# Sum of squares in the slot rounds: two products of rounded operands (head and tail) in place of one full-precision product

## What was changed

The added squares are rounded into a head (a copy to fp32r), and their difference from it is rounded into a tail. The full-precision product of ones with the added squares becomes two products of rounded operands that accumulate in the same bank. The head's stands where the full product stood; the tail's stands behind the four q tails. The matrix of ones is copied once into fp32r. On VectorE the three operations stand one behind the other, each waiting for the one before.

```diff
+        sq_head = sb("h_squares_head", [P, GT], F32R)
+        sq_tail = sb("h_squares_tail", [P, GT], F32R)
+        ones_r = sb("ones_rounded", [P, P], F32R)
...
-            def add_squares(count):
+            dve.tensor_copy(ones_r[:, :], w.ones[:, :]).then_inc(s_sa, 1)
+
+            def add_squares(count, n):
                 dve.wait_ge(s_sq, count)
                 dve.tensor_tensor(sqs[:, :], sq[:, 0], sq[:, 1], ALU.add).then_inc(s_sa, 1)
-            add_squares(KT)
+                dve.wait_ge(s_sa, 3 * n + 2)
+                dve.tensor_copy(sq_head[:, :], sqs[:, :]).then_inc(s_sa, 1)
+                dve.wait_ge(s_sa, 3 * n + 3)
+                dve.tensor_tensor(sq_tail[:, :], sqs[:, :], sq_head[:, :], ALU.subtract).then_inc(s_sa, 1)
+            add_squares(KT, 0)
...
                 if r:
-                    add_squares(2 * rd + KT)
+                    add_squares(2 * rd + KT, rd)
...
-                    add_squares(2 * rd + 2 * KT)
+                    add_squares(2 * rd + 2 * KT, rd + 1)
...
-                pe.wait_ge(s_sa, rd + 1)
+                pe.wait_ge(s_sa, 3 * rd + 3)
                 pe.wait_ge(prep.s_cte, 2 * (rd + 3))
-                pe.matmul(x_ps[:, 0, 0:GT], w.ones[:, :], sqs[:, :], start=True, stop=True).then_inc(s_ss, 1)
+                pe.matmul(x_ps[:, 0, 0:GT], ones_r[:, :], sq_head[:, :], start=True, stop=False)
                 pe.wait_ge(s_ht, 2 * rd + 2)
                 for bank, weights, tile in qs:
                     tails(bank, weights, tile, h_tail, True).then_inc(s_q, 1)
+                pe.wait_ge(s_sa, 3 * rd + 4)
+                pe.matmul(x_ps[:, 0, 0:GT], ones_r[:, :], sq_tail[:, :], start=False, stop=True).then_inc(s_ss, 1)
```

## The program it belongs to

```python
def rmsnorm(x, w, eps=EPS):
    return x * jax.lax.rsqrt(jnp.mean(x * x, axis=-1, keepdims=True) + eps) * w
...
for _ in range(NUM_ITERS):
    sn = rmsnorm(slots, slot_norm_w)
    q_proj = sn @ Wq.T
    scores = jnp.einsum('bkd,bmd->bkm', q_proj, k_proj) * SCALE
    attn = jax.nn.softmax(scores, axis=-2)
    attn = attn / (jnp.sum(attn, axis=-1, keepdims=True) + EPS)
    updates = jnp.einsum('bkm,bmd->bkd', attn, v_proj)
    slots = gru_cell(updates, slots, gru_wih, gru_whh, gru_bih, gru_bhh)
```

## The kernel as it stood

| | us |
|---|---|
| median of 3 runs | 824.59 |
| the runs | 824.52 to 826.96 |
| the profiled execution, its own time | 819.25 |
| span of its trace | 817.5 |
| TensorE matmul busy | 733.5 (90%) |
| VectorE busy | 555.9 (68%) |
| ScalarE busy | 447.4 (55%) |
| GpSimd busy | 266.9 (33%) |

### Profiler output for the unedited kernel

The page is one execution under the profiler, slowest core; times in us unless marked ns, Lnnn a source line. Parts: engine busy times, 40 slices in busy tenths (PEclk is TensorE's granted clock), DMA queues, the critical chain, the costliest instruction groups (busy, mean ns, idle before and its releaser), DMA issues. The chain is left out here.

```text
span 817.5 us, 15388 instructions
## 1 busy us (share of the span) xinstructions
PE 733.5 (90%) x5396; PEld 613.1 (75%) x5396; DVE 555.9 (68%) x1242; ACT 447.4 (55%) x1107; POOL 266.9 (33%) x287
## 2 busy tenths in 40 slices
PE   4689899999977789999999989999999965699995
PEld 3467677777755578988988978889888854588784
DVE  3357777777865747567567657567567685699973
ACT  1234444544543465675675655666675753577863
POOL 5222233334331631121121130221120211577764
PEclk9699999999999999999999999999999986899999
DMA  5599998988963330002000010002000000000000
GB/s 163 153 271 284 288 269 257 259 239 232 280 180 96 110 72 1 1 2 76 2 0 1 25 56 1 1 1 64 14 0 1 2 1 0 0 8 21 14 21 32
DMA packets 86684, 71.45 MB, mean 87 GB/s; under 512 B 27151, under 2 KB 80715, under 8 KB 86603
## 3 DMA queue, kind: packets, MB, share of 16 engines
q1 hardware_dynamic: 69307, 59.54, 25.8%
q10 hardware_dynamic: 17296, 10.88, 4.5%
HBM read 41.43 MB, written 28.97 MB: 86 GB/s over the span
## 5 line engine op out<-in xcount | busy, mean ns | idle before, releaser
L595 POOL TENSOR_TENSOR soft<-soft,neg_top 112x448 f32<-112x448 f32 x64 | 59.6, 932 | 143.8 <-DVE neg_top L624 143.8
L1157 POOL TENSOR_TENSOR h_tail<-x_T,h_head 128x448 fp32r<-128x448 f32 x24 | 37.0, 1560 | 203.0 <-DVE x_T L1331 162.2
L515 ACT COPY prob_T<-pt_ps 112x448 f32<-112x448 f32 x64 | 34.2, 534 | 63.2 <-PE pt_ps L444 63.2
L389 PE MATMUL log_ps<-rhs,lhs 128*112 128x112 f32 x512 | 62.3, 265 | 4.7 <-DMA lhs<-p2c_scratch 4.7
L389 PEld LDWEIGHTS log_ps<-rhs,lhs 128*112 128x112 f32 x512 | 56.0, 180 | 6.6 <-DMA lhs<-p2c_scratch 5.3
L610 DVE COPY p2c_staged<-rel_ps 112x896 f32<-112x896 f32 x32 | 34.9, 1091 | 26.8 <-PE rel_ps L368 20.6
L522 ACT ACTIVATE soft<-soft 112x448 f32<-112x448 f32 x64 | 37.0, 578 | 25.7 <-issue 23.6
L529 ACT COPY c2p_staged<-rel_ps 112x896 f32<-112x896 f32 x32 | 29.0, 906 | 31.5 <-PE rel_ps L368 31.5
L620 DVE TENSOR_TENSOR soft<-log_ps,c2p 112x448 f32<-112x448 f32 x64 | 39.4, 616 | 9.9 <-PE log_ps L389 9.9
L1907 PE MATMUL sums_ps<-wdn_T,hq_T 128*128 128x256 f32 x168 | 41.6, 389 | 3.3 <-ACT hq_T L1691 2.0
L444 PE MATMUL pt_ps<-ident,soft 112*112 112x112 f32 x256 | 38.2, 272 | 3.8 <-ACT soft L522 2.3
(11 more groups left out here) (263 smaller groups left out, 2110.5 us busy)
## 6 DMA issues: line engine op xcount, KB each, us to landing
p2c_scratch<-p2c_staged SPq DMA_DIRECT2D x32, 392.0 KB, 3.8
ctx_rows<-in_ctx_dram SPq DMA_DIRECT2D x5, 1500.0 KB
lhs<-p2c_scratch SPq DMA_DIRECT2D x32, 224.0 KB, 3.9
c2p_scratch<-c2p_staged ACTq DMA_DIRECT2D x32, 168.0 KB, 4.6
c2p<-c2p_scratch SPq DMA_DIRECT2D x32, 168.0 KB, 3.5
c2p_scratch<-c2p_staged ACTq DMA_DIRECT2D x32, 128.0 KB, 3.7
c2p<-c2p_scratch SPq DMA_DIRECT2D x32, 128.0 KB, 3.5
q_scratch<-qk_T SPq DMA_DIRECT2D x8, 448.0 KB, 4.9
```

The source lines that it names most:

```text
L389: mm = pe.matmul(log_ps[0:S, q, i * S:(i + 1) * S], lhs[:, d, 4 * q + i], rhs[:, d, 4 * q + i], start=True, stop=True)
L595: pool.tensor_tensor(t, t, neg_top[:, v % 3, quad(q)].unsqueeze(2).broadcast_to([S, 4, S]), ALU.add).then_inc(s_sub, 1)
L1157: pool.tensor_tensor(h_tail[:, k], h[:, k], h_head[:, k], ALU.subtract).then_inc(s_ht, 1)
```

## Expected

The prediction took the serial chain from the sum of squares to the scores as the bound at each round's head: 8 x 0.9 = 7.2 us plus about 0.5 gives +7.7, so 832 us, between 827 and 836.

## Timing with the edit

Change in run time: +2.6%.

| | before | after |
|---|---|---|
| median, us | 824.56 | 846.87 |
| the runs, us | 821.59 to 826.96 | 842.0 to 847.25 |
| ratio | 1 | 1.0264 (1.0229 to 1.0298) |
| profiled execution, its own time / span | 819.25 / 817.5 | 846.72 / 845.0 |

The account below looks back on a forecast made before the run.

Parts of the forecast that it names:

- the sum of +7.7 us: Whole kernel: +7.2 us in eight later rounds and about +0.5 in the four first rounds, giving 832 us; slower had chance 0.80.
- the logarithm would move behind the q tails: Later rounds: the tail product, behind four q tails, ends at about 514.1 instead of 513.06, moving the chain 1.05 us.
- +0.9: Each of eight later rounds: chain moves by 1.05 us, less 0.15 of slack; 7.2 us in all.
- +0.5 in all: Four first rounds of a group: at most +0.35 us each, with TensorE 0.6 us less loaded; about +0.5 together.
- The copy was taken at 0.38 us: Head of later rounds: copy of 0.38 us and subtraction of about 0.7 were to end near 513.1.
- VectorE and GpSimd might slow each other: Added VectorE work may slow GpSimd's subtraction a little; no size was given.
- the added VectorE work falls where VectorE waits for the scale: All rounds: VectorE's added 13 x 1.1 us was to fall into its wait for the scale.
- The short products did save a little: Later rounds: the matmul time saved was said to lie in TensorE's idle time; first rounds: TensorE 0.6 us less loaded.

## Looking back

### Why the prediction was wrong

The prediction said 832 us (827 to 836); measured were 846.87. The direction held, the sum of +7.7 us did not: it is +22.3.

Some words for what follows: each group of sequences goes through three rounds, and a later round is the second or third of them; the q tails are four products that TensorE makes from the tail of h; a round's length is taken from its logarithm of the sum of squares to the next.

**The main cause is the second product of the sum of squares, the tail product, which stands behind the four q tails and for which the logarithm now waits.** That the logarithm would move behind the q tails the prediction had right in kind. Ahead of the change the full-precision product ran while TensorE waited for GpSimd (from 512.05 to 513.06 us in one later round, with h's tail ready at 512.9), so making it shorter freed nothing there. Behind the change the sum is complete only after the four q tails, and the logarithm, the exponent, the scaling and the scores hang on it. With the tail product left out and all else kept, a later round took 31.52 us instead of 32.55, and the whole stretch of the rounds 381.2 instead of 392.0: 10.8 us, the largest share. In each of the eight later rounds that is 1.03 us, where the prediction had +0.9. For the first rounds of the four groups the prediction had +0.5 in all, net of the time that the short products save; the tail product alone cost 1.0 us in each of the two behind a third round within the loop body, 0.1 at the loop's second turn and 0.5 in the very first (there at a mean granted clock of 0.72 with it and 0.61 without), 2.6 us in all. How much of this is the tail product's place and how much that its operand is late no run separates.

**The copy was taken at 0.38 us, and it took 1.20.** This is the first step that failed: with it a later round became 1.7 us longer and not 0.9. The row it was priced from had a copy made while GpSimd was idle. In every later round the new copy is issued while GpSimd subtracts, and it ends 0.25 us behind it: issued at 527.28, with GpSimd's pair of subtractions running from 525.36 to 528.23, it ends at 528.48. With GpSimd's second subtraction held back the copy took 0.39 us. TensorE waits 1.52 us for it in the place where it waited 0.29 for the addition, and its q tails start 2.37 us behind the addition's start instead of 1.74. The price, read from the run without the tail product against the run with VectorE's work alone, is 31.52 - 30.85 = 0.67 us in each of eight rounds, 5.4 us. The prediction did say that VectorE and GpSimd might slow each other, but put the loss on GpSimd and gave it no number. The trace of before had the clue; a scaling of 22 columns, on VectorE while GpSimd subtracts, min/median/max in ns:

```profile
L135 DVE TENSOR_SCALAR q_dn_scale<-q_dn_amax x4: 178/563/578, 291.9 to 512.4; 128x22 f32<-128x22 f32 x4
```

An operation on 22 columns that takes 178 ns at best and 563 as a rule isn't working, it is waiting. The Trainium skill, "Advanced Engine Details and Errata", section VectorE Performance Modes, says that VectorE's second SBUF port is shared with GpSimd, so that GpSimd's instructions and VectorE's two-port ones block each other, and that the fast mode 2x-2p asks for source and destination in SBUF. The 1.20 us of the copy beside GpSimd and the 0.39 without it agree. The Trainium skill, "GPSIMD Engine Reference", section Key points, names VectorE's instructions with two SBUF inputs as well; the subtraction that makes the tail of the added squares, 1.46 us beside GpSimd and 0.63 without, agrees too.

**That the added VectorE work falls where VectorE waits for the scale was false for the four third rounds.** This is the second step that failed. There the squares of the next group are added right ahead of the gates of this one, and VectorE's queue is what the gates wait for. In three of them the two new operations take 1.23 + 1.46 us, because GpSimd works on the next group's tail, and the gate starts 2.77 us later; in the last, where GpSimd has nothing to do, they take 0.39 + 0.63. A part comes back, since GpSimd is then done and no longer delays the gate's later steps (the subtraction from h takes 0.63 us there instead of 1.35). With VectorE's new work alone the rounds behind a third round became 1.8 us longer, the loop's second turn 0.7 and the end 0.9: 5.2 us. With the two operations moved behind the new h, all else as changed, the kernel gained 4.8 us, and the same periods of its trace 5.0. The changed function is called from two places, and the prediction looked at one of them.

**The short products did save a little, where TensorE's time counted.** Behind a third round the kernel without the tail product took 31.1 us against 31.7 with the full product and the same VectorE work. Twice that and 0.3 at the loop's second turn are 1.5 us. So the parts come to 10.8 + 5.4 + 5.2 - 1.5 = 19.9, beside the 19.8 us that the rounds grew. What the very first round takes up to its logarithm enters this sum only with the 0.5 of the tail product: it was 5.72 us before, 6.79 with VectorE's new work alone and 5.67 without the tail product, and TensorE's mean granted clock there was 0.70, 0.58 and 0.61, so neither step is laid on the new work.

**Outside the rounds** the trace after is 7.7 us longer than that of before, in unchanged code. Against the medians about 2.5 us of the 22.3 are not accounted for by the rounds. The kernel before with nothing but the new tiles reserved began its rounds as late (295.05 us after 289.82 of before and 295.23 of the changed kernel) and was 0.25% slower, with an interval that holds zero. TensorE's mean granted clock ahead of the rounds was 0.96 before, 0.94 changed and 0.94 with the tiles alone, and behind them 0.92, 0.88 and 0.89. Scatter of the granted clock from one execution to the next fits what is seen; it is not shown to be all of it, and an effect of the addresses up to 0.6% is not excluded. What the 2.5 us are stays open.

### What to carry to other kernels

Price an operation from rows in which the other engines do what they will do at the new place: a VectorE copy from SBUF to SBUF beside a running GpSimd operation took three times as long as alone. Follow every call of a changed helper in the order of its engine, for the same lines may be free in one place and stand ahead of the critical work in another. And when a sum is split in two accumulating products, what counts is when the last of them ends: a shorter product that stands behind four others and waits for a later operand gives a later sum.

### What the hardware showed that was not expected

- A VectorE operation held up by GpSimd didn't run slower by a share, it ended at a fixed distance behind GpSimd's instruction. In the changed kernel the copy ended 0.25 us behind the end of the subtraction under way in all twelve places where there was one, and took 1.20 to 1.23 us; in the thirteenth, with GpSimd idle, it took 0.39. An operation on 22 columns, in the kernel before, ended 0.04 behind it (0.56 us instead of 0.18).
- GpSimd is held up too. Where VectorE's addition had started 0.05 us ahead of GpSimd's pair of subtractions and the gates followed without a gap, the pair took 3.77 us; with a copy and a subtraction of VectorE that waited themselves, 2.85. That the one that starts first holds up the other is how these traces read; no run tests the order by itself.
- The full-precision product took 0.6 us more of TensorE's time than the one short product that stood in its place (31.7 against 31.1 us for a round in which that time counted). In the later rounds shown, TensorE's next product starts 0.91 us behind it, and 0.29 behind the short one.
